# A gated cross-attention and ternary-weight convolution block: chunks kept in PSUM, w2 loaded earlier, tokens centred before their scale

## The diff under test

The scaled chunk stays in PSUM, in the bank where the up projection left it; there are four such banks instead of two, and the hidden ring goes. All chunks take one path: ScalarE the middle and left products, GpSimd their sum, VectorE the right tap. w2 is loaded in halves, the first half once the last projection is done, and scaled by GpSimd in five slots. The magnitude sum of w2 is taken in the attention's last units. Two of the eight low parts of wo go from GpSimd to VectorE. In the junction VectorE centres a tile while GpSimd takes the power, and the rows of tiles 2 and 3 are interleaved rather than taken in pairs. In the preamble two token tiles are normalised by ScalarE, and 40 matmuls rather than 24 precede the first work.

```diff
-WAKE = 24
+WAKE = 40
+TOKENS_ON_DVE, TOKENS_ON_ACT = (0, 1), (2, 3)
-W2_BEFORE_TILE = {2: range(0, 8), 3: range(8, 11)}
-W2_LATE = 14
-CONV_PLAN = "GHNHHNNHNNNHNNGH"
+W2_BEFORE_LAST_CONTEXT = range(0, 2)
+W2_BEFORE_TILE = [range(2, 6), range(6, 7), range(7, 13), range(13, 16)]
+W2_LOADS = 4
+WO_LOWS_ON_DVE = 2
 SILU_LATER, TAP_LATER = 3, 2
-CONV_BUFS, HIDDEN_BUFS = 3, 5
+CONV_BUFS, CHUNK_BANKS = 3, 4
-        up_acc, misc, up_spread_acc = banks[:, 4:6], banks[:, 7], banks[:, 3]
+        chunk, misc, up_spread_acc = banks[:, 4:8], banks[:, 7], banks[:, 3]
...
# SyncE
-            sp.wait_ge(pv_done, H)
-            sp.wait_ge(c_low, NP)
+            sp.wait_ge(task_done, NTASKS)
+            load_w2(0)
+            load_w2(1)
+            sp.wait_ge(weight_low, len(BLOCKS) - WO_LOWS_ON_DVE)
+            sp.wait_ge(wo_low_dve, WO_LOWS_ON_DVE)
+            sp.wait_ge(summed, W1_PIECES + W2_PIECES)
             sp.wait_ge(w1_ready, W1_PIECES)
-            for i in range(4):
-                n = W2_PIECES // 4
-                sp.dma_start(w2_stage[:, i * n:(i + 1) * n], w2[:, i * n:(i + 1) * n]).then_inc(w2_in[i], 16)
+            load_w2(2)
+            load_w2(3)
...
# GpSimd
             context_low(6)
-            split_low(wo_block + 6)
-            split_low(wo_block + 7)
+            wait_apart(pool, w2_mean, 1)
+            scale_w2(W2_BEFORE_LAST_CONTEXT)
             context_low(7)
-            for t in range(2):
-                inverse_deviation(t)
-            for t in (2, 3):
+            for t in range(TC):
                 scale_w2(W2_BEFORE_TILE[t])
                 inverse_deviation(t)
-            scale_w2(range(W2_BEFORE_TILE[3][-1] + 1, FC))
-            def add_taps(f):
...
+            def add_left(f):
+                pool.wait_ge(products_done, f + 1)
+                tile = conv[:, f % CONV_BUFS]
+                pool.tensor_tensor(tile, tile, left_tap[:, f % CONV_BUFS], ALU.add).then_inc(left_added, 1)
...
# ScalarE
+            for t in TOKENS_ON_ACT:
+                act.wait_ge(x_in[t // 2], 16)
+                act.activation(xn_in[:, t], x_sb[:, t], ACT.Identity, bias=token_shift[:, t:t + 1], scale=rstd[:, t:t + 1]).then_inc(xn_act_done, 1)
...
-            round_w2(W2_BEFORE_TILE[2])
+            round_w2(range(FC))
             copy_xqT(0)
             copy_xqT(1)
-            round_w2(W2_BEFORE_TILE[3])
-            round_w2(range(W2_BEFORE_TILE[3][-1] + 1, W2_LATE))
+            act.activation(silu_warm[:], minus_half[:, 0:1], ACT.Silu)
             copy_xqT(2)
             copy_xqT(3)
             act.wait_ge(up_spread, TC)
             act.copy(up_scale[:], up_spread_acc).then_inc(up_scale_done, 1)
-            act.activation(silu_warm[:], minus_half[:, 0:1], ACT.Silu)
             def tap_products(f):
...
+                act.wait_ge(chunk_scaled, f + 1)
                 wait(act, act_done, f + 1 - CONV_BUFS)
+                scaled = chunk[:, f % CHUNK_BANKS]
+                act.activation(conv[:, f % CONV_BUFS], scaled, ACT.Identity, bias=conv_bias[:, f:f + 1], scale=taps[:, f, 1:2])
+                act.activation(left_tap[:, f % CONV_BUFS, 1:S], scaled[:, 0:S - 1], ACT.Copy, scale=taps[:, f, 0:1]).then_inc(products_done, 1)
...
# VectorE
+            for i in range(len(BLOCKS) - WO_LOWS_ON_DVE, len(BLOCKS)):
+                dve.wait_ge(weight_high, i + 1)
+                high, low = block_parts(i)
+                dve.tensor_tensor(low, stage[:, i % STAGES], high.bitcast(F32), ALU.subtract).then_inc(wo_low_dve, 1)
             add_context(14)
             add_context(15)
...
+            def normalised(t):
+                if t > 1:
+                    dve.wait_ge(xq_done, t - 1)
+                tile_chain[t % 2].step(dve.tensor_scalar(xn[:, t % 2], x_sb[:, t], mean_var[:, t, 0:1], None, ALU.subtract))
+            def token_step(t):
+                tile_chain[t % 2].before()
+                wait_apart(dve, rstd2_done, t + 1)
+                tile_chain[t % 2].step(dve.tensor_scalar(up_step[:, col[t]], up_max[:, col[t]], rstd[:, col[t]], QUANT_EPS, ALU.mult, ALU.max))
...
-            for tiles in ((0, 1), (2, 3)):
-                for t in tiles:
-                    add_attention((t,))
-                quantise(tiles)
+            for steps in (add_attention, token_stats, mean_variance, variance_eps):
+                steps(0)
+            for steps in (add_attention, token_stats, mean_variance, variance_eps):
+                steps(1)
+            for steps in (normalised, token_max, token_step, token_inverse, token_factor, token_gain, scaled, rounded):
+                for t in range(2):
+                    steps(t)
+            for steps in (add_attention, token_stats, mean_variance, variance_eps, normalised, token_max):
+                steps(2)
+            add_attention(3)
+            token_step(2)
+            token_stats(3)
+            token_inverse(2)
+            token_factor(2)
+            mean_variance(3)
+            token_gain(2)
+            scaled(2)
+            variance_eps(3)
+            rounded(2)
+            for steps in (normalised, token_max, token_step, token_inverse, token_factor, token_gain, scaled, rounded):
+                steps(3)
 
             def scale_hidden(f):
                 dve.wait_ge(up_done, f + 1)
...
-                dve.tensor_tensor(hidden[:, f % HIDDEN_BUFS, 1:S + 1], up_acc[:, f % 2], up_scale[:], ALU.mult).then_inc(hidden_done, 1)
+                dve.tensor_tensor(chunk[:, f % CHUNK_BANKS], chunk[:, f % CHUNK_BANKS], up_scale[:], ALU.mult).then_inc(chunk_scaled, 1)
+            def add_right(f):
+                dve.wait_ge(left_added, f + 1)
+                tile = conv[:, f % CONV_BUFS, 0:S - 1]
+                dve.scalar_tensor_tensor(tile, chunk[:, f % CHUNK_BANKS, 1:S], taps[:, f, 2:3], tile, ALU.mult, ALU.add).then_inc(conv_done, 1)
...
# TensorE
+            pe.wait_ge(summed, W1_PIECES + W2_PIECES)
+            pe.wait_ge(task_low, NTASKS)
+            pe.matmul(proj[:, 0:W2_PIECES], ones[:], abs_sum[:, 1], start=True, stop=True).then_inc(w2_total, 1)
             turn(27)
             weigh(12)
-            pe.wait_ge(task_low, NTASKS)
+            pe.wait_ge(w2_mean, 1)
             wo_ready(1)
...
             for f in range(FC):
-                wait(pe, hidden_done, f - 1)
+                wait(pe, conv_done, f + 1 - CHUNK_BANKS)
                 for c in range(DC):
-                    mm = pe.matmul(up_acc[:, f % 2], w1q[:, c, f * P:(f + 1) * P], xqT[:, c], start=(c == 0), stop=(c == DC - 1))
+                    mm = pe.matmul(chunk[:, f % CHUNK_BANKS], w1q[:, c, f * P:(f + 1) * P], xqT[:, c], start=(c == 0), stop=(c == DC - 1))
```

More of the change, by code:

```diff
@@ L250, in gated_cross_attention_block @@
         ct_high, ct_low = sem("ct_high"), sem("ct_low")
-        weight_high, weight_low = sem("weight_high"), sem("weight_low")
-        stats_done, mean_done, var_done, rstd_done, xn_done = (sem(n) for n in ("stats_done", "mean_done", "var_done", "rstd_done", "xn_done"))
+        weight_high, weight_low, wo_low_dve = sem("weight_high"), sem("weight_low"), sem("wo_low_dve")
+        stats_done, mean_done, var_done, rstd_done, shift_done = (sem(n) for n in ("stats_done", "mean_done", "var_done", "rstd_done", "shift_done"))
+        xn_dve_done, xn_act_done = sem("xn_dve_done"), sem("xn_act_done")
         task_done, task_high, task_low = sem("task_done"), sem("task_high"), sem("task_low")
@@ L471, in _, with inverse_deviation @@
             wait_apart(pool, w2_mean, 1)
-            for t in range(2):
-                inverse_deviation(t)
-            for t in (2, 3):
+            scale_w2(W2_BEFORE_LAST_CONTEXT)
+            context_low(7)
+            def inverse_deviation(t):
+                pool.wait_ge(var2_done, t + 1)
+                pool.tensor_tensor(rstd[:, t:t + 1], var_eps[:, t:t + 1], minus_half[:, t:t + 1], ALU.pow).then_inc(rstd2_done, 1)
+            for t in range(TC):
                 scale_w2(W2_BEFORE_TILE[t])
                 inverse_deviation(t)
-            scale_w2(range(W2_BEFORE_TILE[3][-1] + 1, FC))
-            def add_taps(f):
[L481 to L494, removed]
+                if t == 0:
+                    pool.wait_ge(wo_done, 1)
+                    pool.memset(left_tap[:, :, 0:1], 0.0).then_inc(edges_set, 1)
+            def add_left(f):
+                pool.wait_ge(products_done, f + 1)
+                tile = conv[:, f % CONV_BUFS]
+                pool.tensor_tensor(tile, tile, left_tap[:, f % CONV_BUFS], ALU.add).then_inc(left_added, 1)
+            pool.wait_ge(edges_set, 1)
             for f in range(FC):
-                add_taps(f)
+                add_left(f)
             for f in range(DVE_ROUNDS, FC):
@@ L522, in high_part @@
                     act.activation(dst[:, which % 2], acc, ACT.Identity, bias=bias[:, which:which + 1]).then_inc(task_high, 1)
[L524 to L527, removed]
+            for c in range(2):
+                act.wait_ge(ct_in[0], 16)
```

(115 more changed lines are left out.)

59 lines of the change are left out of this document (14 added, 45 removed).

## The computation

```python
def attention(input_Q, input_K, input_V, Wq, bq, Wk, bk, Wv, bv, Wo):   # 16 heads of 64, 512 tokens
    Q, K, V = _proj(input_Q, Wq, bq), _proj(input_K, Wk, bk), _proj(input_V, Wv, bv)
    attn = softmax(einsum('bhqd,bhkd->bhqk', Q, K) / sqrt(DK))
    context = einsum('bhqk,bhkd->bhqd', attn, V)
    return einsum('bse,de->bsd', heads_joined(context), Wo)

def act_quant(x):
    scale = 127.0 / clip(max(abs(x), axis=-1, keepdims=True), 1e-05)
    return clip(round(x * scale), -128, 127) / scale
def weight_quant(w):
    scale = 1.0 / clip(mean(abs(w)), 1e-05)
    return clip(round(w * scale), -1, 1) / scale
def bit_linear(x, w): return einsum('bsd,hd->bsh', act_quant(x), weight_quant(w))

def ffn(x, w1, conv_w, conv_b, w2):                                     # 512 -> 2048 -> 512
    h = bit_linear(x, w1)
    h = depthwise_conv1d(h, conv_w, conv_b)      # 3 taps along the tokens
    return bit_linear(silu(h), w2)

x = x + tanh(g_xattn[0]) * attention(_layernorm(x), ctx, ctx, ...)
x = x + tanh(g_ffn[0]) * ffn(_layernorm(x), w1, conv_w, conv_b, w2)
```

## Where the time went without the edit

| what | us |
|---|---|
| time, median of 3 (289.06 to 290.54) | 289.34 |
| the profiled execution | 290.05 |
| its span, slowest core (cores 283.6 to 288.3) | 288.3 |
| busy TensorE / VectorE / ScalarE / GpSimd | 245.7 / 208.7 / 188.0 / 161.8 |
| last wo matmul of the token tiles ends | 212.0 |
| first up projection matmul | 222.0 |
| last maximum of the convolution stage ends | 263.8 |
| down projection | 268.3 to 285.0 |
| VectorE of one chunk: scale, tap (18 for 16 chunks), maximum (means) | 0.69, 1.07, 0.66 |
| ScalarE of one chunk: left product, middle product, SiLU (means) | 0.72, 0.80, 0.63 |
| up projection matmuls of a chunk and its four transposes, at a high clock | 1.04 and 0.60 |
| the same in a stretch at a low clock | 1.79 and 1.06 |

### Profiler output for the unedited kernel

One profiled execution on the slowest core, in us unless ns is written; L12 is line 12 of the kernel. 1 busy time (PEld: TensorE's weight loads), 2 busy tenths in 40 slices (PEclk: granted clock), 3 DMA queues, 4 the chain that ended last, 5 costly groups with the idle time before them and its releaser, 6 DMA issues.

```text
span 288.3 us, 4149 instructions; the slowest of 8 cores (283.6 to 288.3 us)
## 1 busy us (share of the span) xinstructions
PE 245.7 (85%) x1348; PEld 185.5 (64%) x1348; DVE 208.7 (72%) x357; ACT 188.0 (65%) x378; POOL 161.8 (56%) x189
## 2 busy tenths in 40 slices
PE   8299873999999999999999979999965787655895
PEld 8288562878778879778788756777843244334242
DVE  1764449298987777978888867853974799998954
ACT  1362564285796798988978878971297397851470
POOL 0392406322684654967746537675695588870560
PEclk9779998699999999999999988999995897985599
DMA  6995213813441252654743503000960000000003
GB/s 162 291 264 144 72 38 111 213 47 104 150 146 42 70 182 76 162 168 130 223 121 113 147 0 75 0 0 27 298 261 0 1 2 0 0 0 0 3 0 146
DMA packets 14070, 28.74 MB, mean 100 GB/s; under 512 B 1632, under 2 KB 1760, under 8 KB 13536
## 3 DMA queue, kind: packets, MB, share of 16 engines
q1 hardware_dynamic: 14048, 28.47, 33.9%
HBM read 27.41 MB, written 1.05 MB: 99 GB/s over the span
## 4 chain that ended last, share of the span: by engine, by line
PE 59%; DVE 16%; POOL 9%; DMA 6%; issue 5%; ACT 4%; SPq 0%; ACTq 0%; DVEq 0%; POOLq 0%
PE banks L984 13%; PE banks L977 9%; PE banks L1028 9%; PE banks L1037 8%; PE banks L1185 6%; PE banks L1052 4%; PE banks L1053 4%; DVE conv L911 4%; DMA act_out<-in_w 4%; DVE chunk_max L920 3%; DMA x_sb<-in_x 2%; DVE hidden L904 2%; PE banks L1002 2%; POOL acts L399 2%; POOL act_out L469 2%
## 5 line engine op out<-in xcount | busy, mean ns | idle before, releaser
L419 POOL TENSOR_SCALAR probs<-probs,inv_sum 128x512 f32<-128x512 f32 x64 | 43.6, 694 | 63.0 <-DVE inv_sum L764 62.9
L550 ACT ACTIVATE probs<-banks,neg_max 128x512 f32<-128x512 f32 x64 | 43.7, 695 | 14.5 <-DVE neg_max L759 14.3
L769 DVE TENSOR_TENSOR ptL<-banks,ptH 128x512 fp32r<-128x512 f32 x64 | 41.0, 682 | 4.0 <-ACT ptH L558 4.0
L558 ACT CAST ptH<-banks 128x512 fp32r<-128x512 f32 x64 | 34.5, 592 | 10.4 <-PE banks L1037 8.4
L1037 PE MATMUL banks<-consts,probs 128*128 128x128 f32 x256 | 35.0, 278 | 6.9 <-DVE ptL L769 5.9
L759 DVE TENSOR_REDUCE neg_max<-banks 128x2 f32<-128x1024 f32 x32 | 38.9, 1217 | 1.4 <-PE banks L1028 1.3
L1037 PEld LDWEIGHTS banks<-consts,probs 128*128 128x128 f32 x256 | 29.6, 143 | 13.4 <-POOL probs L419 6.5
L977 PE MATMUL banks<-wVH,acts 128*128 128x256 f32 x128 | 26.1, 304 | 1.3 <-POOL wVL L399 1.1
L1052 PE MATMUL banks<-ptH,vHL 128*128 128x512 f32 x64 | 25.9, 405 | 0.1
L1174 PE MATMUL banks<-xqT,w1q 128*128 128x512 bf16 x64 | 19.2, 442 | 7.5 <-DVE hidden L904 7.3
L1053 PE MATMUL banks<-ptL,vHL 128*128 128x512 f32 x64 | 25.1, 392 | 0.0
(11 more groups left out here) (125 smaller groups left out, 577.8 us busy)
## 6 DMA issues: line engine op xcount, KB each, us to landing
prep<-in_w SPq DMA_DIRECT2D x48, 256.0 KB, 3.9
act_out<-in_w SPq DMA_DIRECT2D x4, 1024.0 KB, 11.6
stage<-in_wk SPq DMA_DIRECT2D x8, 256.0 KB, 3.6
stage<-in_wq SPq DMA_DIRECT2D x8, 256.0 KB, 4.8
stage<-in_wv SPq DMA_DIRECT2D x8, 256.0 KB, 3.7
stage<-in_wo SPq DMA_DIRECT2D x8, 256.0 KB, 3.6
x_sb<-in_x SPq DMA_DIRECT2D x2, 512.0 KB, 6.3
ct_raw<-in_ctx_t SPq DMA_DIRECT2D x2, 512.0 KB, 9.0
```

Of the source, the lines that this page charges most:

```text
L419: pool.tensor_scalar(tile, tile, inv_sum[:, u % 2, q:q + 1], 1.0, ALU.mult, ALU.mult).then_inc(probs_done, 1)
L550: act.activation(probs[:, u % 2, q], scores[:, u % 2, q], ACT.Exp, bias=neg_max[:, u % 2, q:q + 1], accum_out=row_sum[:, u % 2, q:q + 1]). ...
L558: act.copy(pt_tile(ptH, u, q), turned[:, q]).then_inc(pt_high, 1)
L769: dve.tensor_tensor(pt_tile(ptL, u, q), turned[:, q], pt_tile(ptH, u, q).bitcast(F32), ALU.subtract).then_inc(pt_low, 1)
```

## Expected

VectorE was taken to bound the convolution stage, with the four-bank round and ScalarE close beside it. The sum was 289.3 - 3.1 - 1.1 - 1.3 - 0.7 = 283.1 us; predicted 283.3 us, range 280.3 to 286.8.

## Measured

Faster: a run takes 2.3% less time than it did.

| | before | changed |
|---|---|---|
| time, median of 4 executions each (289.06 to 290.57; 282.06 to 283.95) | 289.94 | 283.33 |
| the profiled execution; its span on the slowest core | 290.05; 288.3 | 283.95; 282.1 |
| ratio, 95% interval | | 0.9768 (0.9739 to 0.9798) |

Run again on another chip the ratio was 0.9825 (0.9782 to 0.9868), still faster, by a little less. All ratios, ranges and means of times here leave out executions in which one die ran at a lower clock.

A forecast was written before the change was run, and what follows sets the result against it.

The forecast's parts named there:

- four terms of the sum: Savings forecast: convolution stage 3.1 us, attention's end 1.1, junction 1.3, preamble 0.7, taken from 289.3 us.
- The mechanism named for the tap: Convolution stage: VectorE's tap is slow with source and target in SBUF while GpSimd adds there; from PSUM 0.75 us.
- what limits a chunk: Convolution stage: VectorE needs about 2.1 us a chunk, bank round about 2.2, ScalarE 2.1; stage 38.7 us, 3.1 less.
- The attention's end: Last context remainder: two wo remainders move to idle VectorE, TensorE's gap closes, 1.1 us less.
- The junction: Before the up projection: tile 2 gets ahead, one transpose and copy stand after the last rounded tile, 1.3 us less.
- The preamble: Token normalisation: two of four tiles leave VectorE's 3.82 us, but GpSimd's weight remainders hold K; 0.7 us less.
- The way to the slower side: Convolution stage: bank round and low clock bind together, stage 46 us, time 290.5 us; slower overall had chance 0.03.
- the four-bank round: Convolution stage: chunk f + 4 waits for chunk f's matmuls, scale, products, add and tap: 5.3 us plus queues.
- the low clock: Convolution stage's start: 1.6 us a chunk in the first three; matmuls and transposes 2.9 us a chunk at this clock.

## Afterwards

### Why the prediction was right, and where it was not

The forecast was 283.3 us (its own sum gave 283.1) and 283.33 was measured. That the two agree so closely is luck. Of the four terms of the sum one was right in size, three missed, in both directions, and the misses nearly cancelled: 3.1 + 1.1 + 1.3 + 0.7 = 6.2 us were forecast, and the same four stretches gave 3.7 + 0.7 + 1.3 + 0.2 = 5.9. The kernel before also measured 289.94 and not the 289.34 that the sum started from.

**The main cause.** 3.7 of the 6.2 us come from the convolution stage, which fell from 41.0 to 37.3 us in the mean of the cores. The larger part of that is one equal path for every chunk. With the old stage put back and all else kept, it took 40.7 us: the table load and the rounding that were moved out of it gave 0.35, less than the cores differ among themselves. With only the one path for every chunk, the scaled chunk still in SBUF, it took 38.4 us, which is 2.2 us more of the gain. The move to PSUM, with its four banks for two and the other order of ScalarE's two products, gave the last 1.15 us, down to 37.3. In the kernel before, the one path alone took the stage from 41.0 to 39.0 us. So the equal path is the larger part, and the move to PSUM as built the smaller. These are stages of profiled executions, and not all on one chip; the unaltered changed kernel had 37.27 us in both of its profiles.

**The mechanism named for the tap** was right. The prediction said that the tap was slow because source and target lay in SBUF while GpSimd added there, and that it would take 0.75 us from PSUM; it took 0.747, where it had been 1.036 in the middle of the stage before. With the chunk in SBUF and GpSimd's add cut to one column it fell from 0.974 to 0.742 us, and the stage from 38.4 to 34.6. The Trainium skill, page "SBUF — State Buffer", section "Who interferes with whom", says that a VectorE instruction with two SBUF inputs contends with a GpSimd one that reads SBUF, and that one with at most one SBUF input, outside VectorE's 2-port modes, does not. The trace agrees: with the chunk in SBUF a tap that began at 238.87, during an add that ended at 239.30 us, took 0.98 us and not 0.73, and ended 0.55 us after the add; a tap that overlapped its add by only 0.19 us also ended 0.55 us after it and took 0.73.

**The step that failed: what limits a chunk.** The prediction held back part of the gain because a bank comes free only after a round of five steps over four banks, "about 2.2 us a chunk", and put the stage's gain at 3.1 us, 41.8 to 38.7 on the slowest core. The period was 1.96 us, and the gain 3.7 in the mean of the cores (41.8 to 37.3 on the slowest). The five steps add up to 5.3 us, or 1.3 a chunk over four banks; the rest of the 2.2 were queues that nothing gave a size. Not the banks but ScalarE held the period. The prediction had ScalarE beside them, at 2.1 us, the sum of its three durations; by their starts the three take 0.68 + 0.57 + 0.72 = 1.97. Cutting GpSimd's 1.27 us step of the round to 0.19 left the period at 1.97. Swapping ScalarE's two products, with the same four banks and the full GpSimd add, took it to 1.86 and the stage to 34.7 us: ScalarE's first product no longer waited for the SiLU issued just ahead of it, and started 0.52 instead of 0.72 us behind it. With that order in both forms, PSUM with its four banks is worth 38.4 - 34.7 = 3.7 us against the SBUF ring. The Trainium skill, page "ScalarE: Activation LUTs", section "What ACT_TABLE_LOAD costs", says that activations back to back overlap by about 93 ns. Here a product of 0.68 us was followed after 0.57, an overlap of 0.11, and a wait for the engine's own last result gave that up and 0.09 us more.

**The attention's end**, forecast at 1.1 us less, gave 0.7. The prediction said that TensorE's gap behind the last context remainder would close, and it did. The step that missed is the size of the gap. TensorE sat idle there for 0.43 us; by starts, 0.81 us passed where 0.23 is usual, so 0.6 was to be had. In the changed kernel no two starts of this stretch of wo matmuls lie more than 0.33 us apart. The other 0.1 are two matmuls for the sum of w2 (192.50 to 192.79 us before), which no longer stand in this stretch. The two weight remainders that went to VectorE, with two SBUF inputs and beside GpSimd's own subtractions, took 1.73 us each, where its subtractions that read PSUM take 0.68. With the gap closed, that cost the stretch little. This is read from the two traces; no run put the remainders back.

**The junction**, forecast at 1.3 us less, gave 10.14 - 8.81 = 1.3, but not by the step named. The prediction said that behind the last rounded tile one transpose and copy would stand, not two. One did, but the way from the last rounding to the first matmul stayed 2.4 us on the slowest core, because ScalarE's table load (216.90 to 218.18) now stands there and delays its work on tile 2. What became shorter is the way from the end of the wo matmuls to the last rounding, from 7.65 us (211.98 to 219.63) to 6.25 us (212.00 to 218.25), and from 7.68 to 6.23 in the mean of the cores: VectorE centres without waiting for the power (before, it sat idle 1.02 us for it at 215.45), and rounds tile 2 at 214.78 and tile 3 at 217.82, where before it rounded both together at 218.88. This is read from the two traces; no run separates it.

**The preamble**, forecast at 0.7 us less, gave 0.2. The prediction expected GpSimd's weight remainders to hold K; it did not see that the new operation that prepares ScalarE's share has two SBUF inputs. On 4 columns it took 1.22 us, through the whole of a GpSimd subtraction of 1.26 us. With GpSimd held back until it was done, it took 0.16 us, and 0.7 us came back. Something like it stood there before: the first of the four normalisations began 0.06 us after the same subtraction and took 1.48 us of their 3.82.

**The way to the slower side**, in which the four-bank round and the low clock bind together, did not happen: in the middle of the stage the clock stood at its upper level, 2.4 GHz. Busy time by stretch in the changed kernel (its length, then TensorE, its weight loads, VectorE, ScalarE, GpSimd, then the granted clock, the share of DMA, GB/s):

```profile
220.60:230.00 9.40, 7.35 (x30) 3.06 (x31) 5.70 (x9) 7.00 (x12) 4.38 (x4) 0.87 0.01 3
230.00:240.00 10.00, 7.82 (x44) 4.26 (x43) 9.94 (x17) 9.53 (x16) 6.51 (x6) 1.00 0.00 0
```

and of the kernel before:

```profile
222.00:232.00 10.00, 7.09 (x23) 2.59 (x24) 6.58 (x8) 5.27 (x8) 4.41 (x5) 0.80 0.00 1
232.00:242.00 10.00, 7.90 (x40) 4.34 (x39) 9.32 (x15) 8.77 (x16) 9.75 (x8) 0.88 0.01 2
242.00:252.00 10.00, 7.75 (x41) 4.17 (x39) 10.00 (x14) 8.43 (x14) 7.96 (x7) 0.95 0.00 0
```

At full clock TensorE needs 1.04 + 0.60 us of a chunk's 1.96, so it is not the limit. At the start of the stage the clock was low as feared: its first 1.9 us ran at 0.50 of full speed. What the higher clock itself gave was not separated. VectorE at 10.00 of 10.00 us before and 9.94 after shows why busy time alone could not tell the cause: before, a part of it was waiting inside the taps.

**What stays open.** The gain of the one path is measured, but not taken apart: it has 16 taps rather than 18, no first product on GpSimd (8 chunks, 1.07 us each with the old stage put back), and a regular step of the two engines. The trace shows all three. What the four banks give beside the move to PSUM was not separated either, nor was what the 40 first matmuls instead of 24 do to the preamble.

### What to carry to other kernels

Where VectorE and GpSimd work side by side, count VectorE's SBUF inputs: with two of them an operation of 512 columns, and even one of 4 (1.22 us, and 0.16 alone), can last as long as the GpSimd operation beside it, and the profile calls that busy time. One input in PSUM removed it here (taps of 0.75 us), and an order in which the two alternate removed most of it (0.73 and 0.98). On an in-order engine, put the instruction that waits for the engine's own last result behind one that doesn't. Here the swap of two lines was worth 2.6 us in the stage, more than the 1.15 us of the move to PSUM as it was made.

### What the runs showed of the hardware that was not expected

- A regular pattern hides most of the exclusion: in equal chunks the taps with two SBUF inputs alternate between 0.73 and 0.98 us, where at the start of the same stage they take 1.16 to 1.82 us.
- GpSimd is held up too: its add took 1.40 us in the mean before, 1.27 beside taps that read PSUM. In the kernel before, its product of 512 columns took 0.76 us alone and 1.30 beside a tap with two SBUF inputs.
- VectorE multiplies a PSUM bank in place by an SBUF operand in 0.69 us, as fast as it wrote the product to SBUF (0.68).
- The trace gives ScalarE's operations longer durations when they are packed: in the reordered kernel its SiLU reads 0.69 us rather than 0.63 and its middle product 0.84 rather than 0.78, while VectorE sets the pace and its own round, by starts, is shorter than before.
